# Attention written as slots: the scores matmul of a group is issued one place earlier in TensorE's order

## The chip, the cores and the metric

The kernel runs on one core of a Trainium2 chip. The metric is the device time of one execution in microseconds (us). The engines of the core are TensorE (PE in the profile, its weight loads PEld), VectorE (DVE), ScalarE (ACT), GpSimd (POOL) and SyncE (SP, which here only issues DMAs). Each engine works through its own instructions in the order in which they were written; engines wait for each other by semaphores.

## What is computed

Two layers, each an attention-like stage followed by a mixture of experts, on 16 sequences of 128 tokens with 128 features. The change lies in the first stage of the first layer:

```
q = (query @ Wq + bq)            # 16 heads of 8 features
k = (key @ Wk + bk);  v = (value @ Wv + bv)
score_prev = einsum('bhqd,bhkd->bhqk', q, k[:, :, :l1]) * SCALE
score_self = (q * k[:, :, l1:]).sum(-1) * SCALE
weights = softmax(concat([masked score_prev, score_self]))
attn = einsum('bhqk,bhkd->bhqd', weights[..., :-1], v[:, :, :l1]) + weights[..., -1:] * v[:, :, l1:]
out = attn @ Wo + bo
```

The result of each sequence goes through a router (the two best of 24 experts), and its rows are scattered to the experts' regions in memory. Then follow the experts, a masked pooling, and a second mixture of experts.

## The kernel before

The attention stage handles one sequence b after another, as a pipeline of 22 steps. Step i projects sequence i-1 (queries, keys, values), does the scores, the softmax and half of the values of sequence i-2, finishes the values of sequence i-3, does the output projection and the router's logits of sequence i-4, the router's picks of i-5 and the scatter of i-6. Steps 0 to 7 and 16 to 21 are written out, steps 8 to 15 are a loop. Each engine has its own `step` function, and the order of the lines in it is the order of that engine's queue.

The 16 heads of a sequence form four groups of four, and a group k passes through these stations:

- **Scores** (`scores`, L753, matmul L761): one 128x128 by 128x512 matmul on TensorE into one of two banks, `psA[k % 2]`. The first group of a sequence waits for the operands that GpSimd spreads over the heads: `kexp` (`expand`, L668, from `kA`) and the queries in `qexp` (L671, from `qb`).
- **Softmax**: VectorE takes the maximum (`below_maximum`, L1384, written mx below) and joins it with the own score (L1387 in odd groups, L1389 in even ones, written ntop). In even groups VectorE subtracts it (L1391) and ScalarE takes the exponential from SBUF (L1109); in odd groups ScalarE takes the exponential straight from the bank, with the maximum as bias (L1115).
- **Turn** (`turned_weights`, L763, L770): four transposes on TensorE, which wait for the exponential; ScalarE copies the result back (L1125).
- **Values** (`weighted_values`, L773, L783): eight small matmuls, which wait for that copy.

A step of TensorE has four slots. Before the change slot k holds the scores of group k, the turn of group k-1, the values of group k-2, and then a set of small matmuls, a different one in each slot:

- first slot: the transpose of a finished attention row (L797) and the value projections (L801, L802)
- second slot: the projections of query and key (L813 to L815) and the output projection, turned (L820)
- third slot: the transposes of the attention output (L836), the router's ranks (L841, L842) and the own score (L844, from `prod`)
- fourth slot: the transposes of the next input (L855, L856), the output projection (L862) and the router's logits (L863)

What the small matmuls feed: ScalarE's queries `qb` (L1162) and VectorE's `kA` (L1464) and `prod` (L1470) follow the second slot; VectorE's logits `lg` (L1439) and `rows` (L1443) follow the fourth. In VectorE's order `lg` and `rows` stand ahead of the maximum of group 0, and `kA` and `prod` ahead of the maximum of group 2. In ScalarE's order a copy of the finished values, oT (L1152, which waits for the values of the last group of a sequence, done in the second slot), stands ahead of the exponential of group 1, and that one ahead of `qb`.

Beside this, SyncE loads the next inputs and, with about 90% of the DMA engines' time, fills the experts' regions with blank rows and loads the experts' weights.

Of the kernel before, what the change touches and what calls it, by code (L numbers as in the profile page):

```python
# [51 lines left out]
def attention_moe_kernel(nc, a, out, xs0_dram, ys_dram, ys1_dram):  # L52
    ctx = ExitStack()
    with ctx:
# [330 lines left out]
        def result_banks(b):  # L385
            if known(b) and b >= B - 2:
                return psA[b % 2][:, 0:P], psA[b % 2][:, P:P + E0]
            return ps_a, ps_lg
# [25 lines left out]
        def known(i):  # L414
            return type(i) is int

        def active(i, lag):

            return not known(i) or 0 <= i - lag < B
# [5 lines left out]
        def atleast(eng, s, v):  # L425

            if not known(v) or v > 0:
                eng.wait_ge(s, v)
# [316 lines left out]
        def _(pe):  # L745
# [7 lines left out]
            def scores(i, p, j):  # L753

                if not active(i, 2):
                    return
                b = i - 2
                if j == 0:
                    pe.wait_ge(qexp_pool, b + 1)
                    pe.wait_ge(kexp_ready, b + 1)  # L760
                pe.matmul(psA[j % 2][:, :], qexp[p][:, j, :], kexp[p].rearrange("p g k -> p (g k)"), start=True, stop=True).then_inc(a_in_ps, 1)  # L761

            def turned_weights(i, g, lag):  # L763

                if not active(i, lag):
                    return
                b = i - lag
                pe.wait_ge(exp_done, 4 * b + (g + 1))
                for j in range(NJ):
                    m = pe.transpose(psT[g % 2][:, j * P:(j + 1) * P], ps[g % 2][:, j, :], ident[:, :])  # L770
                m.then_inc(pT_in_ps, 1)

            def weighted_values(i, q, g, lag):  # L773

                if not active(i, lag):
                    return
                b = i - lag
                pe.wait_ge(pT_ready, 4 * b + (g + 1))
                if g == 0:
                    pe.wait_ge(v_ready, b + 1)  # L780
                    atleast(pe, oT_ready, b)
                for t in range(NG):
                    m = pe.matmul(psO[32 * t:32 * (t + 1), (g // 2) * P:(g // 2 + 1) * P], v32[q][:, NJ * t + g, :],  # L783
                                  pT[g % 2][:, t * P:(t + 1) * P], start=(g % 2 == 0), stop=(g % 2 == 1))
                m.then_inc(pv_done, 1)

            def step(i, p, n):

                scores(i, p, 0)
                turned_weights(i, 3, 3)  # L790
                weighted_values(i, 1 - p, 2, 3)
                if active(i, 4):
                    pe.wait_ge(att_ready, i - 3)
                    if active(i, 1):
                        pe.wait_ge(x_read, i)
                    atleast(pe, aT_ready, i - 4)
                    pe.transpose(ps_att, att[p][:, :], ident[:, :]).then_inc(att_in_ps, 1)  # L797
                if active(i, 1):
                    pe.wait_ge(x_read, i)
                    atleast(pe, v_ready, i - 1)  # L800
                    pe.matmul(ps_v, xfT[1 - p][:, 0:P], wv[:, :], start=True, stop=True)  # L801
                    pe.matmul(ps_vs, xfT[1 - p][:, P:2 * P], wv[:, :], start=True, stop=True)  # L802


                scores(i, p, 1)
                turned_weights(i, 0, 2)
                weighted_values(i, 1 - p, 3, 3)
                if active(i, 1):
                    if known(i) and i == 1:
                        pe.wait_ge(cb_ready, 1)  # L810
                    atleast(pe, a_ready, i - 4)
                    atleast(pe, mid_read, i - 1)
                    pe.matmul(ps_q, wq[:, :], xfT[1 - p][:, P:2 * P], start=True, stop=True)  # L813
                    pe.matmul(ps_k, wk[:, :], xfT[1 - p][:, 0:P], start=True, stop=True)
                    pe.matmul(ps_ks, wk[:, :], xfT[1 - p][:, P:2 * P], start=True, stop=True).then_inc(kqv_in_ps, 1)  # L815
                if active(i, 4):
                    if known(i) and i == 4:
                        pe.wait_ge(w_rest, 16 * 8)
                    pe.wait_ge(attT_ready, i - 3)
                    pe.matmul(ps_aT, wo[:, :], attT[p][:, :], start=True, stop=True).then_inc(aT_in_ps, 1)  # L820


                scores(i, p, 2)
                turned_weights(i, 1, 2)
                weighted_values(i, p, 0, 2)
                if active(i, 1):
                    pe.wait_ge(prod_ready, i)
                elif i <= B + 2:
                    atleast(pe, a_ready, i - 4)
                m = None  # L830
                if active(i, 3):
                    pe.wait_ge(oT_ready, i - 2)
                    if known(i) and i == 3:
                        pe.wait_ge(pool_const, ORDER_CONSTS)
                    for k in range(2):
                        m = pe.transpose(ps_o[:, k * P:(k + 1) * P], oT[:, k * P:(k + 1) * P], order[:, :])  # L836
                if active(i, 5):
                    if known(i) and i == 5:
                        pe.wait_ge(pool_const, CONSTS)
                    pe.wait_ge(picks_ready, i - 4)  # L840
                    pe.matmul(ps_rank, before[:, :], picked[1 - p][:, :], start=True, stop=True)  # L841
                    m = pe.matmul(ps_tot, onesb[:, :], picked[1 - p][:, :], start=True, stop=True)  # L842
                if active(i, 1):
                    m = pe.matmul(ps_self, prod[:, :], ind[:, :], start=True, stop=True)  # L844
                if m is not None:
                    m.then_inc(mid_in_ps, 1)


                scores(i, p, 3)
                turned_weights(i, 2, 2)  # L850
                weighted_values(i, p, 1, 2)
                if active(i, 0):
                    atleast(pe, aT_ready, i - 3)
                    pe.wait_ge(s_in[p], 32 * (n + 1))
                    pe.transpose(ps_xf[:, 0:P], xin[p][:, :], ident[:, :])  # L855
                    pe.transpose(ps_xf[:, P:2 * P], fin[p][:, :], ident[:, :]).then_inc(x_in_ps, 1)  # L856
                if active(i, 4):
                    if not known(i) or i < B + 2:
                        pe.wait_ge(mid_read, i)
                    pe.wait_ge(aT_ready, i - 3)  # L860
                    rows_bank, logits_bank = result_banks(i - 4)
                    pe.matmul(rows_bank, attT[p][:, :], wo[:, :], start=True, stop=True)  # L862
                    pe.matmul(logits_bank, aT[p][:, :], gate0[:, :], start=True, stop=True).then_inc(y_in_ps, 1)  # L863

            pipeline(pe, step)


# [943 lines left out]
```

## Time and profile before

| | |
|---|---|
| median of 3 runs | 514.54 us (514.26 to 515.82) |
| profiled execution | 515.48 us, span 513.7 us |
| mean granted TensorE clock | 0.912 of full speed |
| busy over the span | PE 415.8 us (81%), DVE 304.8 (59%), ACT 236.8 (46%), POOL 225.8 (44%) |
| scores, 128 matmul passes | 70.7 us on PE |
| turns, 256 transposes | 41.5 us on PE, 19.8 us of idle ahead of them |
| maxima of the groups, 64 | 44.0 us on DVE, 13.5 us of idle ahead of them |

The busy share is a mean over stages with different limits. The attention stage fills about the first 218 us of the span; the first expert tile's matmuls begin at 232 us. In a timeline each row begins with the start and the duration in us; an "x2" row joins neighbouring instructions of the same kind, and the bracket at the end is the idle time of that engine just before, with what ended it.

### The profile page before, as it was taken

What the parts mean: (1) busy time and instruction counts of PE and PEld (TensorE: products, weight loads), DVE (VectorE), ACT (ScalarE), POOL (GpSimd) and SP (SyncE); (2) the same over time, 40 slices, a digit from 0 to 9 for tenths busy, and PEclk for the clock granted to TensorE, in tenths of its full rate; (3) what the DMA queues carried; (4) which work ended last, traced back from release to release, by engine and by line L of the source; (5) the groups of instructions that cost most, each with busy time, mean ns of one, the idle gap of its engine ahead of it and who ended that gap; (6) DMA issues with size and microseconds to landing.
All of it is one profiled execution on the core that took longest, in us unless ns stands there. A gap on an engine that the chain in (4) does not pass through costs nothing.

```text
span 513.7 us, 11389 instructions
## 1 busy us (share of the span) xinstructions
PE 415.8 (81%) x2728; PEld 286.0 (56%) x2729; DVE 304.8 (59%) x1224; ACT 236.8 (46%) x702; POOL 225.8 (44%) x260
## 2 busy tenths in 40 slices
PE   3588888898999999509999999448878989999940
PEld 2344445455555554308999999314664566777730
DVE  2558899788888888732333333234757426666634
ACT  1266656566766676315555555105633213343310
POOL 3336676243333343353444444364377503555540
PEclk9999998899999999758999999855969989999975
DMA  2006998779888999946667776140011121222207
GB/s 60 10 13 140 259 244 196 180 192 220 208 207 211 255 242 248 300 117 185 180 183 181 183 182 163 51 130 0 23 52 53 47 48 35 75 71 66 66 17 243
DMA packets 58356, 71.09 MB, mean 138 GB/s; under 512 B 8738, under 2 KB 34583, under 8 KB 58192
## 3 DMA queue, kind: packets, MB, share of 16 engines
q1 hardware_dynamic: 53008, 61.15, 47.5%
q0 software_dynamic: 4736, 8.47, 5.0%
q10 hardware_dynamic: 576, 1.06, 0.6%
q8 instruction: 14, 0.23, 0.2%
q14 instruction: 22, 0.18, 0.1%
HBM read 35.58 MB, written 36.37 MB: 140 GB/s over the span
## 4 chain that ended last, share of the span: by engine, by line
PE 42%; DVE 5%; DMA 4%; issue 2%; ACT 2%; POOLq 0%; POOL 0%; SPq 0%; DVEq 0%; ACTq 0%
PE bank L898 9%; PE bank L892 8%; PE bank L1059 6%; PE bank L1075 3%; PE bank L999 2%; PE bank L1074 2%; PE bank L1065 2%; PE bank L988 1%; PE bank L989 1%; PE bank L952 1%; PE bank L941 1%; PE bank L884 1%; PE bank L959 1%; DMA qexp<-layer_outputs 1%; PE bank L1054 1%
## 5 line engine op out<-in xcount | busy, mean ns | idle before, releaser
L1203 ACT ACTIVATE hT<-bank,w 128x128 f32<-128x128 f32 x176 | 50.6, 368 | 54.3 <-PE bank L892 54.1
L680 POOL DMA_INDIRECT expert_rows<-rows,slots x32 | 31.7, 989 | 96.0 <-DVE slots L1408 91.1
L761 PE MATMUL bank<-qexp 128*128 128x512 f32 x128 | 70.7, 635 | 0.8 <-POOL qexp L671 0.8
L692 POOL DMA_INDIRECT expert_outputs<-yb,idr x44 | 43.2, 983 | 54.3 <-DVE yb L1558 54.3
L770 PEld LDWEIGHTS bank<-ident,ps 128*128 128x128 f32 x256 | 28.5, 143 | 66.3 <-ACT ps L1109 38.4
L741 POOL DMA_INDIRECT layer_outputs<-w_all,idr x40 | 39.3, 983 | 52.1 <-DVE w_all L1755 48.5
L770 PE MATMUL bank<-ident,ps 128*128 128x128 f32 x256 | 41.5, 286 | 19.8 <-ACT ps L1109 13.8
L1125 ACT ACTIVATE pT<-bank 128x512 f32<-128x512 f32 x64 | 38.2, 597 | 38.3 <-PE bank L770 38.3
L1384 DVE TENSOR_REDUCE mx<-bank 128x4 f32<-128x512 f32 x64 | 44.0, 688 | 13.5 <-PE bank L761 10.2
L898 PE MATMUL bank<-w_all,hT 128*128 x352 | 49.5, 284 | 1.3 <-issue 0.6
L892 PE MATMUL bank<-xT,w 128*128 128x128 f32 x352 | 48.8, 283 | 1.0 <-DVE xT L1551 0.5
L898 PEld LDWEIGHTS bank<-w_all,hT 128*128 128x128 f32 x352 | 42.6, 191 | 6.6 <-issue 5.8
L892 PEld LDWEIGHTS bank<-xT,w 128*128 128x128 f32 x352 | 44.0, 197 | 2.9 <-issue 1.9
L731 POOL DMA_INDIRECT expert_rows<-rows,places x32 | 30.8, 961 | 23.8 <-DVE rows L1654 14.9
L1115 ACT ACTIVATE ps<-bank,ntop 128x128 f32<-128x128 f32 x128 | 36.5, 379 | 0.9 <-DVE ntop L1387 0.9
L1059 PE MATMUL bank<-wgu,w_all 128*128 x80 | 34.3, 510 | 2.3 <-DVE w_all L1738 2.3
L1297 ACT ACTIVATE aux<-bank 128x176 f32<-128x176 f32 x40 | 12.7, 317 | 47.1 <-PE bank L1059 47.1
L1109 ACT ACTIVATE ps<-ps 128x512 f32<-128x512 f32 x32 | 20.1, 629 | 29.2 <-DVE ps L1391 29.2
L668 POOL TENSOR_TENSOR qexp<-kA,rowmask 128x512 f32<-128x512 f32 x16 | 16.6, 1038 | 30.9 <-DVE kA L1464 29.7
L1550 DVE COPY number<-xt 128x1 uint32<-128x1 uint32 x45 | 6.9, 154 | 35.6 <-PE bank L884 35.6
L783 PE MATMUL bank<-pT,qexp 128*32 128x128 f32 x512 | 27.7, 289 | 0.1
L1557 DVE COPY idr<-number 128x1 uint32<-128x1 uint32 x44 | 6.8, 154 | 29.7 <-PE bank L898 29.7
(288 smaller groups left out, 894.2 us busy)
## 6 DMA issues: line engine op xcount, KB each, us to landing
expert_rows<-fill SPq DMA_DIRECT2D x64, 390.0 KB, 6.4
w<-in_L_ffn_w_dram SPq DMA_DIRECT2D x40, 258.0 KB, 2.9
w_all<-in_L_ffn_w_dram SPq DMA_DIRECT2D x24, 256.0 KB, 5.7
xt<-expert_rows SPq DMA_DIRECT2D x45, 65.0 KB
w_all<-expert_rows SPq DMA_DIRECT2D x40, 65.0 KB, 1.8
qexp<-expert_outputs SPq DMA_DIRECT2D x4, 512.0 KB, 4.1
qexp<-layer_outputs SPq DMA_DIRECT2D x4, 512.0 KB, 5.7
aux<-in_L_ffn_b_dram SPq DMA_DIRECT2D x1, 1536.0 KB
```

Source lines behind the costliest of these rows:

```text
L680: g.indirect_dma_start(xs0_dram, bass.IndirectOffsetOnAxis(ap=slots[p][:, k:k + 1], axis=0), rows[k][:, i - 6, :], None).then_inc(scattere ...
L692: g.indirect_dma_start(ys_dram, bass.IndirectOffsetOnAxis(ap=idr[r][:, 0:1], axis=0), yb[r][:, :], None, bounds_check=YS1 - 1, oob_is_err= ...
L741: g.indirect_dma_start(ys1_dram, bass.IndirectOffsetOnAxis(ap=idr1[r][:, 0:1], axis=0), yb1[r][:, :], None, bounds_check=YS1 - 1, oob_is_e ...
L761: pe.matmul(psA[j % 2][:, :], qexp[p][:, j, :], kexp[p].rearrange("p g k -> p (g k)"), start=True, stop=True).then_inc(a_in_ps, 1)
L770: m = pe.transpose(psT[g % 2][:, j * P:(j + 1) * P], ps[g % 2][:, j, :], ident[:, :])
L892: pe.matmul(banks[c][:, 0:P], w1[r][:, c * P:(c + 1) * P], xT[r % 2][:, :], start=True, stop=True).then_inc(hid_in_ps, 1)
L898: m = pe.matmul(banks[6 + r % 2][:, 0:P], hT[r % 2][:, c, :], w2_all[:, bass.ds(e, 1), c * P:(c + 1) * P].rearrange("p o d -> p (o d)"), s ...
L1059: pe.matmul(banks[2 + j % 2][:, 0:2 * F1], xT1[j % 2][:, :], wgu1[:, bass.ds(e, 1), :].rearrange("p o f -> p (o f)"), start=True, stop=Tru ...
L1115: m = s.activation(ps[1][:, t, :], psA[1][:, t * P:(t + 1) * P], ACT.Exp, bias=ntop[:, h:h + 1])
L1125: s.activation(pT[g % 2][:, :], psT[g % 2][:, :], ACT.Identity).then_inc(pT_ready, 1)
L1203: s.activation(hT[r % 2][:, c, :], banks[c][:, 0:P], ACT.Gelu, bias=w1[r][:, F0 + c:F0 + c + 1]).then_inc(gelu_done, 1)
L1384: cm.link(v.tensor_reduce(ofg(mx), view, AX_X, ALU.max, negate=True))
```

## The change

In each of the four slots of TensorE's step the turn now comes first, and the scores come second and belong to the group after the one of before: group k-1 is turned, then group k+1 is scored, then the values of group k-2 and the small matmuls follow. The last slot of a step so scores group 0 of the next sequence. No other engine's order is changed, and no instruction is added or left out. The turn of group k-1 waits for its exponential, which has read bank `psA[(k+1) % 2]`, so the bank is free when the scores of group k+1 are written.

```
             def step(i, p, n):
-                scores(i, p, 0)
                 turned_weights(i, 3, 3)
+                scores(i, p, 1)
                 weighted_values(i, 1 - p, 2, 3)
...
-                scores(i, p, 1)
                 turned_weights(i, 0, 2)
+                scores(i, p, 2)
                 weighted_values(i, 1 - p, 3, 3)
...
-                scores(i, p, 2)
                 turned_weights(i, 1, 2)
+                scores(i, p, 3)
                 weighted_values(i, p, 0, 2)
...
-                scores(i, p, 3)
                 turned_weights(i, 2, 2)
+                scores(i + 1, 1 - p, 0)
                 weighted_values(i, p, 1, 2)
```

## Rows read from the trace of the kernel before

**Rows 1.** Busy time by stage (start:end, length, engines, granted clock, DMA share, GB/s):

```profile
29.17:64.44 35.27, 30.28 (x229) 16.94 (x229) 26.74 (x73) 22.87 (x67) 18.74 (x19) 1.00 0.60 151
64.44:104.95 40.51, 34.55 (x244) 20.45 (x244) 34.92 (x112) 23.49 (x69) 22.12 (x21) 0.92 0.83 209
104.95:195.23 90.28, 83.41 (x648) 48.84 (x648) 75.36 (x297) 62.01 (x184) 31.97 (x32) 1.00 0.89 219
195.23:205.00 9.77, 9.10 (x67) 4.53 (x67) 8.54 (x35) 7.04 (x20) 2.02 (x2) 1.00 0.96 251
```

**Rows 2.** Timeline of one settled step, 118.9 to 130.5 us:

```profile
118.99 0.69 DVE L1384 TENSOR_REDUCE mx<-bank 128x4 f32<-128x512 f32 x1 [0.24 <-ACT ps L1115]
...
119.92 0.69 DVE L1391 TENSOR_TENSOR ps<-bank,ntop 128x512 f32<-128x512 f32 x1
...
120.56 1.02 PE L761 MATMUL bank<-qexp 128*128 128x512 f32 x2
...
121.42 0.60 PE L770 MATMUL bank<-ident,ps 128*128 128x128 f32 x4
...
121.95 0.42 PE L783 MATMUL bank<-pT,qexp 128*32 128x128 f32 x8
...
122.86 0.39 PE L815 MATMUL bank<-xfT,wk 128*128 128x128 f32 x2
122.89 1.15 ACT L1115 ACTIVATE ps<-bank,ntop 128x128 f32<-128x128 f32 x4
...
123.89 0.41 ACT L1162 ACTIVATE qb<-bank,cbias 128x128 f32<-128x128 f32 x1
...
124.58 0.35 DVE L1464 SCALAR_TENSOR_TENSOR kA<-bank,valid 128x128 f32<-128x128 f32 x1
...
124.85 0.34 DVE L1470 SCALAR_TENSOR_TENSOR prod<-bank,cself,qb 128x128 f32<-128x128 f32 x1
125.08 1.03 POOL L668 TENSOR_TENSOR qexp<-kA,rowmask 128x512 f32<-128x512 f32 x1
...
125.83 0.32 DVE L1389 TENSOR_TENSOR ntop<-mx,nself 128x4 f32<-128x4 f32 x1
126.08 1.03 POOL L671 TENSOR_TENSOR qexp<-qb,headmask 128x512 f32<-128x512 f32 x1
126.18 0.69 DVE L1391 TENSOR_TENSOR ps<-bank,ntop 128x512 f32<-128x512 f32 x1
...
127.58 0.66 PE L770 MATMUL bank<-ident,ps 128*128 128x128 f32 x4 [0.68 <-ACT ps L1109]
...
128.17 0.43 PE L783 MATMUL bank<-pT,qexp 128*32 128x128 f32 x8
...
129.16 1.10 PE L761 MATMUL bank<-qexp 128*128 128x512 f32 x2
...
129.36 0.18 DVE L1439 TENSOR_TENSOR lg<-bank,gate0bB 128x24 f32<-128x24 f32 x1 [0.23 <-PE bank L863]
129.48 0.49 DVE L1443 TENSOR_TENSOR rows<-bank,boB 128x128 f32 x2
...
130.39 0.69 DVE L1384 TENSOR_REDUCE mx<-bank 128x4 f32<-128x512 f32 x1 [0.43 <-ACT ps L1115]
```

**Rows 3.** Timeline of an early step, 48.5 to 51 us:

```profile
48.68 0.40 ACT L1162 ACTIVATE qb<-bank,cbias 128x128 f32<-128x128 f32 x1
...
49.17 0.35 DVE L1470 SCALAR_TENSOR_TENSOR prod<-bank,cself,qb 128x128 f32<-128x128 f32 x1 [0.60 <-issue]
...
49.74 1.04 POOL L671 TENSOR_TENSOR qexp<-qb,headmask 128x512 f32<-128x512 f32 x1
...
50.16 0.64 DVE L1389 TENSOR_TENSOR ntop<-mx,nself 128x4 f32<-128x4 f32 x1
```

**Rows 4.** Timeline, the tail of the stage, 222 to 226 us:

```profile
223.08 0.17 DVE L1408 CAST slots<-slotf 128x2 uint32<-128x2 f32 x1 [3.36 <-DMA expert_rows<-rows,slots]
```

**Rows 5.** Timeline, a turn after a long idle, 91 to 93 us:

```profile
91.98 0.93 PE L770 MATMUL bank<-ident,ps 128*128 128x128 f32 x4 [1.55 <-ACT ps L1109]
```

More of the change, by code:

```diff
@@ L787, in step @@
             def step(i, p, n):
-                scores(i, p, 0)
                 turned_weights(i, 3, 3)
+                scores(i, p, 1)
                 weighted_values(i, 1 - p, 2, 3)
@@ L802, in step @@
                     pe.matmul(ps_vs, xfT[1 - p][:, P:2 * P], wv[:, :], start=True, stop=True)
-                scores(i, p, 1)
                 turned_weights(i, 0, 2)
+                scores(i, p, 2)
                 weighted_values(i, 1 - p, 3, 3)
@@ L820, in step @@
                     pe.matmul(ps_aT, wo[:, :], attT[p][:, :], start=True, stop=True).then_inc(aT_in_ps, 1)
-                scores(i, p, 2)
                 turned_weights(i, 1, 2)
+                scores(i, p, 3)
                 weighted_values(i, p, 0, 2)
@@ L846, in step @@
                     m.then_inc(mid_in_ps, 1)
-                scores(i, p, 3)
                 turned_weights(i, 2, 2)
+                scores(i + 1, 1 - p, 0)
                 weighted_values(i, p, 1, 2)
```

## The prediction

> **What bounds the kernel now.** I read the busy times by stage first, then the timeline of one settled step, then single spots. From 104.95 to 195.23 us eight steps run at full clock in 90.28 us, 11.29 us each; TensorE is busy 83.41 us of it and VectorE 75.36 us [rows 1]. Neither is full by that count, so the step has to be followed in time. I count from the first maximum, mx0, at 118.99 us, taken as 0; the next mx0 is at 11.40 [rows 2].
>
> The reader is to see a ring between VectorE and TensorE. VectorE goes from mx0 to the subtraction of group 2 (at 7.19) almost without a pause. ScalarE's exponential follows, and the turn of group 2 starts 1.40 after the subtraction, at 8.59, having waited 0.68 for it. Then come the values, the small matmuls of the fourth slot and the scores of the next group 0. From here two branches lead back to VectorE. One is the logits: `lg` starts at 10.37, 1.78 after the turn, and VectorE had waited 0.23 for it. The other is the scores: they start at 10.17 and mx0 follows 1.23 later, after another wait of 0.43. (The bracket names an ACT instruction, whose end falls at the same moment; mx0 of group 0 doesn't need that one, but the scores.) So VectorE sets the pace from mx0 to the subtraction, TensorE from the turn to mx0, and the scores' branch is the later of the two. VectorE loses 0.66 us a step there.
>
> **The change part by part.** Each turn is still followed by the same matmuls; the scores alone move, from the end of the small matmuls to directly behind the turn. One scores matmul holds TensorE for 0.86 us (120.56 to the turn at 121.42 [rows 2]). So every score comes earlier, and every values matmul and small matmul comes 0.86 later behind its turn. What that buys and costs:
>
> Gain: mx0 no longer waits for its scores. That is 0.24 to 0.43 us a step and no more, since elsewhere in this step no maximum has a wait in front of it: the scores are there before VectorE comes to them.
>
> Cost 1, the logits. They come 1.78 + 0.86 = 2.64 us after the turn of group 2. VectorE takes them, then `rows` (done 0.61 after `lg` starts: 129.36 to 129.97), and only then mx0. So mx0 starts 3.25 after the turn, where it was 2.81 (127.58 to 130.39): 0.44 us later in every step that has logits. The wait that goes (scores) is replaced by a longer one right ahead of it in VectorE's queue.
>
> Cost 2, the queries. The chain is turn of group 0, values of the last group, oT, exponential of group 1, `qb`, `prod`. After the change the turn of group 0 starts as soon as its exponential allows, at 0.93 + 1.40 = 2.33 (subtraction at 119.92, and the same 1.40 as from the other subtraction to its turn). Values 0.59 after a turn that waited (127.58 to 128.17), plus 0.86: 3.78. The exponential of group 1 begins 0.94 after the values (121.95 to 122.89), at 4.72; `qb` 1.00 later, at 5.72; `prod` 0.49 after `qb` begins where it has to wait for it (48.68 to 49.17 [rows 3]), at 6.21. VectorE is there at 5.86 as now, so it waits 0.35. `kA` is ahead of that and isn't late: its key projection (L815) starts 0.91 after the values, at 4.69, ends 0.39 later at 5.08, and `kA` starts at 5.59.
>
> Cost 3, GpSimd. ntop of group 2 starts 0.98 after `prod` (124.85 to 125.83). Today that is 6.84, inside GpSimd's `kexp` (6.09 to 7.12): the row lasts 0.32 us instead of 0.17 and ends 0.04 after `kexp` does. In the early step ntop starts inside the queries' spreading (49.74 to 50.78), lasts 0.64 us and ends 0.02 after it [rows 3]. So a 128x4 ntop is held while GpSimd's tensor operation runs. After the change ntop starts at 6.21 + 0.98 = 7.19. `kexp` hasn't moved, since `kA` hasn't, so GpSimd's second operation has begun at 7.09 and runs to 8.12. ntop is held to its end, and the subtraction starts at 8.12 + 0.07 = 8.19 instead of 7.19.
>
> The Trainium skill has the rule for this on the page "SBUF — State Buffer", section "Who interferes with whom": a VectorE instruction with two SBUF inputs and a GpSimd instruction that reads SBUF exclude each other, the one that comes first holds the shared ports to its end, and the other stands still. The two holds in the rows agree with it. By the rule coming 0.1 us after the start of the second operation costs its full length, which speaks against this change; without it the subtraction would start at 7.19 + 0.20 = 7.39.
>
> Sum of a settled step: subtraction 8.19, turn 9.59, logits 12.23, next mx0 12.84. Against 11.40 that is 1.44; I take 1.4. Bounds: 0.63 if ntop gets in ahead of GpSimd's second operation (subtraction 7.39, turn 8.79, mx0 12.04); the margin for that is 0.10 us here, and the starts vary by 0.17 between neighbouring steps, so it may happen in some. Upwards: ntop could lose another turn of 1.03.
>
> What costs nothing: scores of the next group 0 now wait for `kexp` and the spread queries in the fourth slot, ahead of the values, the input transposes and the logits. The queries are spread by 8.12, the scores come at about 9.59 + 0.49, so 1.9 us of cover. Inputs are transposed 0.86 later, and SyncE's next load waits for that; the input is needed two steps on, so nobody waits. The third slot's matmuls come 0.86 later too; VectorE reads them after its late subtraction. The other queues keep their order.
>
> Now over the stage. Eight settled steps [rows 1]: 8 x 1.4 = 11.2. The first three (29.17 to 64.44): `prod` waits for `qb` already [rows 3] and ntop already comes after GpSimd's second operation, so only the 0.86 is added: 2.6. The three between (64.44 to 104.95) run 13.5 us each, with holds by GpSimd and some time at a lower clock; between 0.86 and 1.4 each, I take 1.1: 3.3. If those stalls happened not to come again, 40.51 - 3 x 11.29 = 6.6 us would be given back; if they come more often, as much is lost. The last step (195.23 to 205.00) has no queries to project: 0.4. Together 17.5 us.
>
> Tail: before the plan of the experts VectorE waits 3.36 us for a scatter to land [rows 4], in a stretch where SyncE's weight loads, issued back to back since 172 us, still fill the DMA engines. Those loads start with the last input load, which by then is late by 2.6 + 3.3 + 5 x 1.4 = 12.9 us; the attention behind it is late by 17.5. The loads are 4.6 us further ahead, and most of that wait can go: between 0 and 3.4, I take 3.
>
> So 515.48 + 17.5 - 3.0 = 530.0 for the profiled execution (span 513.7, 1.8 around it). The median of the runs is 0.9 lower: forecast 529.0 us.
>
> **The rivals.**
>
> - *ntop gets in first.* The three early steps, the three after them and the eight settled ones cost 0.86, 0.86 and 0.63 each: 2.6 + 2.6 + 5.0 + 0.4 - 3.0 = 7.6, 522 us. For it: a margin of 0.10 us. Against it: nothing in VectorE's own order is ahead of today's time, and the wait for `qb` alone uses up more than the margin.
> - *TensorE's clock falls.* Ahead of the turn of group 2 the scores no longer fill the wait. The exponential of group 1 ends at 4.72 + 1.15 = 5.87; its turn, the scores and the start of the values take 1.45 from there, and I estimate 0.9 for values and small matmuls, so the third slot ends near 8.2. The turn comes at 9.59: TensorE idles some 1.3 us. After an idle of 1.55 us the turn at 91.98 took 0.93 instead of 0.66 [rows 5], in a stretch with a mean clock of 0.92; after 0.68 it didn't [rows 2]. (The Trainium skill, page "TensorE: Matmul & The Clock Gate", section "What's actually happening", has the slow clock as the default, released by activity; the rows agree in direction.) A fall in a step costs up to the 13.5 - 11.29 = 2.2 us of the stretch with such falls. In all eight settled steps: 529 + 18 = 547 us.
> - *Faster: the scores' lateness is all that counts.* If the logits reach VectorE in time after all (place: VectorE's first wait of a step; price: the 0.24 to 0.43 us that mx0 waits now, over 14 steps some 5 us), 510 us. It decides where the logits come less than 0.4 us later than today. For it: TensorE turns less often on an unready exponential, so the whole ring could slide forward. Against it: VectorE waits for `lg` already now, and its order hasn't changed.
> - *No change.* The loss is given back by the stalls between 64 and 105 us (6.6) and the tail (3.4), with the smaller of the settled costs: 515 us.
>
> **How the numbers follow.** Forecast, ntop held in most settled steps: 0.52, own range 523 to 536. ntop first: 0.21. Clock: 0.14. Faster: 0.07. No change: 0.06. The range 517 to 542 leaves out the faster case, most of the no-change one and the upper part of the clock case. A difference of 0.3%, 1.5 us, is what a measurement of this kernel can tell from none. Faster by more than that 0.07, within it 0.06, slower 0.87, as the cases stand.
>
> **What would show it.** In a settled step of the changed kernel: a period near 12.7 us; a wait of about 1.1 us ahead of `lg` and none ahead of mx0; `prod` waiting some 0.35 us; ntop of group 2 lasting 0.9 to 1.0 us, with its end at the end of GpSimd's second operation; TensorE idle 1.2 us ahead of the turn of group 2. The wait at 223 us of before should be shorter. The prediction is wrong if settled steps take 11.3 us or less, if the logits don't wait, or if `qb` is ready before VectorE comes to `prod`.

## The result: 2.6% slower, and the profile after

The changed kernel takes 527.67 us (median of 9 runs, 526.28 to 529.81), the kernel before in the same comparisons 514.4 us. The ratio is 1.0259, 95% interval 1.0238 to 1.028. The forecast was 529.0 us. The profiled execution took 526.97 us, with a span of 525.2 us against 513.7.

The busy times of the same stages as in [rows 1], of the kernel after (start:end, length, engines, granted clock, DMA share, GB/s):

```profile
28.58:66.16 37.58, 30.45 (x228) 17.15 (x228) 26.76 (x74) 23.21 (x67) 19.36 (x24) 1.00 0.58 148
66.16:106.86 40.70, 33.31 (x244) 19.24 (x244) 34.17 (x112) 23.89 (x69) 22.12 (x21) 0.96 0.79 198
106.86:207.80 100.94, 85.21 (x648) 49.89 (x649) 80.42 (x297) 62.90 (x184) 31.96 (x32) 1.00 0.82 204
207.80:217.97 10.17, 8.32 (x59) 4.21 (x59) 7.73 (x29) 6.46 (x20) 2.03 (x2) 1.00 0.94 280
```

Against [rows 1] the first three steps grew by 2.31 us, the middle three by 0.19, the eight settled ones by 10.66 and the last by 0.40. So the place of the loss is the settled step: 12.62 us instead of 11.29, at full clock in both. TensorE runs the same matmuls in it (648 records in both): of the 10.66 us, 8.86 are more idle time on TensorE and 1.80 more busy time (85.21 us instead of 83.41).

One settled step of the kernel after, from its timeline. The first maximum of this step stands at 122.62, the next one at 135.37:

```profile
122.62 0.68 DVE L1384 TENSOR_REDUCE mx<-bank 128x4 f32<-128x512 f32 x1
...
128.24 0.40 ACT L1162 ACTIVATE qb<-bank,cbias 128x128 f32<-128x128 f32 x1
...
128.71 1.04 POOL L668 TENSOR_TENSOR qexp<-kA,rowmask 128x512 f32<-128x512 f32 x1
128.74 0.35 DVE L1470 SCALAR_TENSOR_TENSOR prod<-bank,cself,qb 128x128 f32<-128x128 f32 x1 [0.18 <-ACT qb L1162]
...
129.02 0.69 DVE L1384 TENSOR_REDUCE mx<-bank 128x4 f32<-128x512 f32 x1
...
129.70 1.03 POOL L671 TENSOR_TENSOR qexp<-qb,headmask 128x512 f32<-128x512 f32 x1
129.75 1.01 DVE L1389 TENSOR_TENSOR ntop<-mx,nself 128x4 f32<-128x4 f32 x1
...
130.79 0.69 DVE L1391 TENSOR_TENSOR ps<-bank,ntop 128x512 f32<-128x512 f32 x1
...
132.20 0.66 PE L770 MATMUL bank<-ident,ps 128*128 128x128 f32 x4 [1.26 <-ACT ps L1109]
...
134.84 0.18 DVE L1439 TENSOR_TENSOR lg<-bank,gate0bB 128x24 f32<-128x24 f32 x1 [1.10 <-PE bank L863]
134.96 0.49 DVE L1443 TENSOR_TENSOR rows<-bank,boB 128x128 f32 x2
...
135.37 0.68 DVE L1384 TENSOR_REDUCE mx<-bank 128x4 f32<-128x512 f32 x1
```

Three things are to be seen. `prod` now waits for `qb`. ntop of group 2 begins 0.05 us behind GpSimd's second operation (129.75 against 129.70) and takes 1.01 us instead of the 0.32 of [rows 2]; it ends when that operation ends, and the subtraction and TensorE's turn come late with it. And VectorE waits 1.10 us for the logits, while the maximum behind them no longer waits for its scores. Over the whole kernel the page says the same in two rows: TensorE's idle time ahead of turns rose from 19.8 to 35.0 us, VectorE's ahead of maxima fell from 13.5 to 5.7:

```profile
L770 PE MATMUL bank<-ident,ps 128*128 128x128 f32 x256 | 42.4, 289 | 35.0 <-ACT ps L1109 18.7
...
L1384 DVE TENSOR_REDUCE mx<-bank 128x4 f32<-128x512 f32 x64 | 43.9, 686 | 5.7 <-PE bank L761 5.4
```

### The profile page after: what moved, and what is told of

Read it like the earlier page. It is cut to its first block, busy times and chain, and to the rows that moved or that the text cites. A ratio compares the mean times of both kernels' runs of the same rounds, so it can differ in the third digit from the quotient of the medians.

```text
span 525.2 us, 11385 instructions
## 1 busy us (share of the span) xinstructions
PE 417.1 (79%) x2728; PEld 287.5 (55%) x2729; DVE 308.4 (59%) x1224; ACT 238.8 (45%) x702; POOL 226.6 (43%) x260
## 4 chain that ended last, share of the span: by engine, by line
PE 41%; DVE 5%; DMA 4%; issue 2%; ACT 1%; POOLq 0%; POOL 0%; SPq 0%; DVEq 0%; ACTq 0%
PE bank L898 8%; PE bank L892 8%; PE bank L1059 6%; PE bank L1075 3%; PE bank L999 2%; PE bank L1074 2%; PE bank L1065 2%; PE bank L988 1%; PE bank L989 1%; PE bank L952 1%; PE bank L884 1%; PE bank L959 1%; DMA qexp<-expert_outputs 1%; PE bank L1054 1%; DMA qexp<-layer_outputs 1%
## 5 line engine op out<-in xcount | busy, mean ns | idle before, releaser
L761 PE MATMUL bank<-qexp 128*128 128x512 f32 x128 | 68.0, 614 | 1.3 <-POOL qexp L671 1.3
L770 PEld LDWEIGHTS bank<-ident,ps 128*128 128x128 f32 x256 | 27.3, 142 | 44.2 <-ACT ps L1109 24.1
L783 PEld LDWEIGHTS bank<-pT,qexp 128*32 128x32 f32 x512 | 10.1, 108 | 47.6 <-ACT pT L1125 47.2
```

## The experiments

In the first four runs one part of the change is undone, or one wait added to it. The theory is the one of the prediction: two separate costs, the logits behind the turn of group 2, and the queries' chain, which brings ntop behind GpSimd's second operation.

**Scores of group 2 back**

```
                 turned_weights(i, 0, 2)
-                scores(i, p, 2)
                 weighted_values(i, 1 - p, 3, 3)
...
                     pe.matmul(ps_aT, ...)
+                scores(i, p, 2)
```

> The scores of group 2 go back behind the projections in the second slot; the three other scores stay where the change put them. Theory (two separate costs: the logits come 0.86 us later, and the queries' chain comes later and pushes ntop of group 2 behind GpSimd's second operation): the queries' projections follow the values again, prod doesn't wait, ntop of group 2 is held only to the end of GpSimd's first operation, and the subtraction of group 2 comes about 7.2 us after the first maximum instead of 8.1. The logits still make VectorE wait about 1.1 us. Settled step 12.6 - 0.85 = 11.75 us, total 518 to 521 us. Rival 1 (the logits alone cost): settled step stays near 12.6, total 527. Rival 2 (the queries alone cost): settled step 11.3 or less, total 513 to 515.

Measured: 518.52 us, ratio to before 1.0074 (1.0047 to 1.01). In its settled step (timeline) `prod` waits for nothing, ntop ends with the first of GpSimd's operations again, and the logits still come late:

```profile
126.14 0.34 DVE L1470 SCALAR_TENSOR_TENSOR prod<-bank,cself,qb 128x128 f32<-128x128 f32 x1
...
126.38 1.04 POOL L668 TENSOR_TENSOR qexp<-kA,rowmask 128x512 f32<-128x512 f32 x1
...
127.12 0.32 DVE L1389 TENSOR_TENSOR ntop<-mx,nself 128x4 f32<-128x4 f32 x1
...
131.52 0.18 DVE L1439 TENSOR_TENSOR lg<-bank,gate0bB 128x24 f32<-128x24 f32 x1 [1.10 <-PE bank L863]
```

The eight settled steps take 92.91 us, 11.61 each. What is left over 11.29 is the logits' cost, 0.33 a step.

**Scores of the next group 0 back**

```
                 turned_weights(i, 2, 2)
-                scores(i + 1, 1 - p, 0)
                 weighted_values(i, p, 1, 2)
...
                     pe.matmul(logits_bank, ...)
+                scores(i + 1, 1 - p, 0)
```

> The scores of the next sequence's group 0 go back to the end of the fourth slot, behind the logits; the three other scores stay where the change put them. Theory: the logits come 1.78 us after the turn again, so the wait ahead of lg falls from 1.1 to some 0.2 us and mx0 waits for its scores again (0.2 to 0.4); prod still waits, and ntop of group 2 is still held about 1 us by GpSimd's second operation. Settled step 12.6 - 0.4 = 12.2 us, total 522 to 525 us. Rival 1 (the logits alone cost): 11.3 us a step, total 513 to 515. Rival 2 (the queries alone cost): 12.6, total 527.

Measured: 523.45 us, ratio 1.0171 (1.0145 to 1.0197). The settled steps take 98.19 us, 12.27 each. The mirror image of the last run:

```profile
127.42 0.35 DVE L1470 SCALAR_TENSOR_TENSOR prod<-bank,cself,qb 128x128 f32<-128x128 f32 x1 [0.22 <-ACT qb L1162]
...
128.35 1.04 POOL L671 TENSOR_TENSOR qexp<-qb,headmask 128x512 f32<-128x512 f32 x1
...
128.43 0.98 DVE L1389 TENSOR_TENSOR ntop<-mx,nself 128x4 f32<-128x4 f32 x1
...
132.63 0.18 DVE L1439 TENSOR_TENSOR lg<-bank,gate0bB 128x24 f32<-128x24 f32 x1 [0.24 <-PE bank L862]
...
133.66 0.69 DVE L1384 TENSOR_REDUCE mx<-bank 128x4 f32<-128x512 f32 x1 [0.43 <-ACT ps L1115]
```

Neither rival (the logits alone, the queries alone) fits the two runs.

**Both back.** Both edits above; only the scores of groups 1 and 3 stay ahead of the values.

> Scores of group 2 and of the next group 0 both back in their old places; only those of groups 1 and 3 stand ahead of the values. Theory: neither cost is left, and the two that stay ahead hand VectorE nothing that it waits for: settled step 11.2 to 11.35 us, total 513 to 516 us, no difference from the kernel before. Rival (moving any scores ahead of the values costs, by making the values, the transposed row and the third slot late): a settled step of 11.5 or more, total above 517.

Measured: 515.41 us (10 runs), ratio 1.002 (1.0004 to 1.0037), within what I call no change. The settled steps take 90.05 us against 90.28. So the loss, but for a rest of at most 0.4%, sits in two of the four moved scores. Undone one at a time they give back 9.15 (group 2) and 4.22 us (group 0), together 13.4; undone together 12.26.

**GpSimd's second operation behind ntop.** The changed kernel and one wait:

```
                 pool.wait_ge(qb_ready, i)
+                if active(i, 2):
+                    pool.wait_ge(chain_m, 7 * (i - 2) + 5)     # ntop of group 2 is done
                 g.tensor_tensor(qexp[1 - p]...
```

> The changed kernel with one wait more: GpSimd starts its second operation of a step (the spread of the queries) only when VectorE has done ntop of group 2. All scores stay ahead. Theory (the 0.95 to 1.02 us that ntop takes are a hold by that operation): ntop takes about 0.2 us again, the subtraction of group 2 comes 0.8 us earlier, the spread queries end some 0.3 us later and nobody waits for them. prod still waits 0.2 and lg still 1.1 us. Settled step 12.6 - 0.8 = 11.8 us, the first steps gain about 0.5 each, total 518 to 521 us. Rival (ntop waits for its operands and GpSimd's end only falls at the same moment): ntop stays near 1 us or the time turns up ahead of it, settled step 12.6, total 527.

Measured: 516.48 us, ratio 1.0046 (1.0029 to 1.0064), 11 us less than the changed kernel. Its settled step (two lines were added, so ntop is L1391 and the second operation L673) and its first three stages:

```profile
134.81 0.35 DVE L1472 SCALAR_TENSOR_TENSOR prod<-bank,cself,qb 128x128 f32<-128x128 f32 x1 [0.28 <-ACT qb L1164]
...
135.79 0.17 DVE L1391 TENSOR_TENSOR ntop<-mx,nself 128x4 f32<-128x4 f32 x1
...
136.10 1.04 POOL L673 TENSOR_TENSOR qexp<-qb,headmask 128x512 f32<-128x512 f32 x1 [0.38 <-DVE ntop L1391]
...
140.04 0.18 DVE L1441 TENSOR_TENSOR lg<-bank,gate0bB 128x24 f32<-128x24 f32 x1 [0.64 <-PE bank L865]
```

```profile
29.26:65.01 35.75, 30.45 (x228) 17.14 (x228) 24.07 (x72) 23.20 (x67) 18.52 (x25) 1.00 0.58 147
65.01:101.90 36.89, 31.93 (x243) 18.70 (x243) 31.52 (x115) 23.94 (x69) 23.41 (x22) 1.00 0.89 221
101.90:196.56 94.66, 85.19 (x648) 49.86 (x648) 74.57 (x296) 63.21 (x184) 32.31 (x32) 1.00 0.86 215
```

ntop takes 0.17 us with the same operands, and it comes 0.98 us behind `prod`, as in the changed kernel (1.01 there): the 1.01 us that it lasted there were a hold by GpSimd's operation, not a late input. The settled step falls to 11.83 us, as expected. The total fell below the expected 518 to 521, because the middle three steps fell too, from 40.70 to 36.89 us, with their clock full. The wait ahead of `lg` is 0.64 and not 1.1, since VectorE now reaches `lg` later: it waits 0.37 us for the third slot's matmuls on the way.

**The same wait in the kernel before.** The last run left open whether those middle holds belong to the change.

> The kernel before with the wait of the last run alone: GpSimd's second operation of a step starts when VectorE has done ntop of group 2. All scores in their old places. Theory (ntop is held by GpSimd's operations, and the 2.74 and 1.51 us of two ntops between 64 and 105 us are such holds, behind which TensorE idles and its clock falls): the first three steps gain about 0.45 each, the middle three (40.5 us) some 3 to 5 together, with the clock full there, the settled steps 0 to 0.15 each (ntop still comes inside the first operation). Total 507 to 511 us. Rival (the middle steps are slow for another reason, a scatter or the DMA's load): the middle three stay above 39.5 us, total 512 to 514.

Measured: 509.56 us, ratio 0.9916 (0.9886 to 0.9947): faster than the kernel before.

```profile
29.24:62.74 33.50, 30.28 (x228) 16.93 (x228) 25.09 (x74) 22.93 (x67) 18.52 (x25) 1.00 0.58 152
62.74:98.87 36.13, 31.66 (x243) 18.33 (x243) 32.59 (x112) 23.54 (x69) 23.43 (x22) 1.00 0.91 229
98.87:189.20 90.33, 83.40 (x648) 48.85 (x648) 75.39 (x297) 62.12 (x184) 32.37 (x32) 1.00 0.89 224
```

The middle three steps lose 4.38 us and the first three 1.77; the settled ones, where ntop came ahead of the second operation already, lose nothing. So the holds in the first six steps were there before the change. With the wait in both kernels the change still costs 516.48 - 509.56 = 6.9 us (6.5 if each is taken against the runs of before beside it, 514.59 and 514.19); so of its 13 us, by subtraction, about half are the logits and the late queries by themselves, and about half the hold.

**Logits first.** If VectorE waits for the logits and then for the next scores, these should follow the turn at once, and the values of group 1 can come last. Beside the fourth slot, the scores of group 1 stand between the values and the small matmuls of the first slot; the scores of groups 2 and 3 are in their old places.

```
                 turned_weights(i, 2, 2)
-                scores(i + 1, 1 - p, 0)
-                weighted_values(i, p, 1, 2)
-                ... input transposes
                 ... output projection and logits
+                scores(i + 1, 1 - p, 0)
+                ... input transposes
+                weighted_values(i, p, 1, 2)
```

> Fourth slot in another order: turn of group 2, output projection and logits, scores of the next group 0, input transposes, values of group 1. First slot: turn, values, scores of group 1, small matmuls. Scores of groups 2 and 3 in their old places. Theory (VectorE waits only for the logits and the next scores; whatever stands between the turn of group 2 and those sets the period, and the values of group 1 can wait): lg comes 1.0 to 1.2 us after the turn instead of 1.78, VectorE no longer waits ahead of lg or mx0 and is bound by its own queue: settled step 10.7 to 11.0 us, total 507 to 511. Rival (the late values of group 1 make the next turn or oT late and cost what is gained): settled step 11.2 to 11.6, total 513 to 517.

Measured: 515.04 us (10 runs), ratio 1.0028 (1.0004 to 1.0052): no gain, where I had expected some 5 us. The settled steps take 91.31 us, 11.41 each, and neighbours alternate between 11.03 and 11.64 us. These numbers are the ones expected of the rival, that the late values of group 1 cost what is gained; the timeline points elsewhere, and the run after this one tells the two apart. Two neighbouring steps:

```profile
123.31 1.04 POOL L668 TENSOR_TENSOR qexp<-kA,rowmask 128x512 f32<-128x512 f32 x1
...
124.05 0.32 DVE L1389 TENSOR_TENSOR ntop<-mx,nself 128x4 f32<-128x4 f32 x1
...
127.28 0.17 DVE L1439 TENSOR_TENSOR lg<-bank,gate0bB 128x24 f32<-128x24 f32 x1
...
134.95 1.04 POOL L671 TENSOR_TENSOR qexp<-qb,headmask 128x512 f32<-128x512 f32 x1
...
135.07 0.94 DVE L1389 TENSOR_TENSOR ntop<-mx,nself 128x4 f32<-128x4 f32 x1
```

The logits no longer make VectorE wait in the first of the two. But VectorE is now early, `prod` waits for `qb` by 0.28 us in every second step, and ntop there falls 0.12 us behind the start of GpSimd's second operation: the same hold.

**Logits first, and GpSimd's second operation behind ntop**

> Both edits of the two runs beside it: logits and the next scores right behind the turn of group 2, and GpSimd's second operation behind ntop of group 2. Theory: the two gains lie in different places (VectorE's wait at the start of a step; ntop's hold in the first six steps) and add up: settled step 10.7 to 10.9 us, early and middle steps as in the run with the wait alone or faster, total 502 to 506 us. Rival (the added wait makes the spread queries late for scores that now come earlier): settled step 11.2 or more, total above 509.

Measured: 506.7 us, ratio 0.986 (0.9827 to 0.9892), 0.7 above the expected range and the best kernel of this study. The settled step takes 87.32 / 8 = 10.92 us:

```profile
97.83:185.15 87.32, 82.26 (x648) 50.15 (x648) 74.04 (x297) 62.02 (x184) 32.30 (x32) 1.00 0.91 225
```

TensorE is busy 82.26 of these 87.32 us. The values of group 1 are as late here as in the run above (2.11 us after the turn of group 2 in the steps compared: 137.45 to 139.56 there, 141.65 to 143.76 here), so it was the hold, not they, that ate the gain there. Against the runs of before beside them (514.19 us) the two edits alone were worth 0.9 us of loss and 4.6 of gain, together 7.5 of gain: the order of TensorE pays only once the hold is gone.

## Why the prediction came out, and which term was mis-sized

**The gain** (mx0 no longer waits for scores): seen, and only as a shift of the wait to `lg`.

**Cost 1, the logits.** `lg` starts 2.64 us after the turn (132.20 to 134.84), as worked out; mx0 0.53 later instead of 0.61. Undoing that part alone gives back 0.34 us a settled step (12.62 to 12.27), where 0.44 stood in the sum.

**Cost 2, the queries.** Counted from mx0 at 122.62, `qb` starts at 5.62 (predicted 5.72) and `prod` at 6.12 (6.21). The wait ahead of `prod` is 0.18 us in this step and 0.27 in its neighbour, not 0.35: the step was sized some 0.1 us too large.

**Cost 3, GpSimd.** ntop at 7.13 (7.19), GpSimd's second operation at 7.08 (7.09), the subtraction at 8.17 (8.19), the turn at 9.58 (9.59), mx0 at 12.75 (12.84). ntop takes 0.95 to 1.02 us in all settled steps but the last: it came behind the start of that operation each time, by 0.05 us here and by 0.03 to 0.11 in these seven steps, where 0.10 had been worked out (in the last by 0.32, and it takes 0.73). The run with the wait shows that the hold is the cause. The Trainium skill, page "SBUF — State Buffer", section "Who interferes with whom", adds that a VectorE instruction with at most one SBUF input, outside the two-port modes, doesn't contend with GpSimd; the trace agrees: the maximum at 129.02, which reads PSUM, takes its usual 0.69 us beside GpSimd's first operation.

**Sum of the settled steps.** 10.66 us were measured for 11.2 predicted; the first three cost 2.31 for 2.6, the last 0.40 for 0.4.

**The middle three steps** are the term that failed: +3.3 was predicted, +0.19 came. I had taken 0.86 to 1.4 per step and the return of the stalls for a matter of chance. From one turn of group 2 to the next the three steps take 14.05, 13.49 and 12.97 us before and 14.06, 13.88 and 12.76 after. In the first two it matters with which GpSimd operation ntop ends. Timelines of the first of these steps, before and then after:

```profile
74.30 2.74 DVE L1389 TENSOR_TENSOR ntop<-mx,nself 128x4 f32<-128x4 f32 x1
...
75.98 1.03 POOL L652 TENSOR_TENSOR poolbias<-prebias,is_pre 128x512 f32<-128x512 f32 x1
```

```profile
76.80 1.98 DVE L1389 TENSOR_TENSOR ntop<-mx,nself 128x4 f32<-128x4 f32 x1
...
77.70 1.04 POOL L652 TENSOR_TENSOR poolbias<-prebias,is_pre 128x512 f32<-128x512 f32 x1
```

Before, ntop starts in GpSimd's first operation and is held through the second and third, to 77.04. After, it starts in the second and is held to the end of the same third one, 78.78. Its lateness costs nothing there. In the second step ntop ends with the second operation in both kernels (1.51 us before, 0.75 after). In the third it ends with the first one before (0.17 us) and with the second after (0.77 us), and yet the step is 0.21 us shorter: a stretch of lower clock is gone there. Busy times of 14 us each, before and after (the clock is the third number from the end):

```profile
91.00:105.00 14.00, 12.06 (x82) 7.12 (x82) 10.36 (x44) 8.38 (x24) 4.00 (x4) 0.88 0.75 190
```

```profile
91.00:105.00 14.00, 12.18 (x95) 6.82 (x94) 11.16 (x40) 8.72 (x25) 5.22 (x6) 1.00 0.81 195
```

With the added wait in both kernels, and the clock full in both, the change costs 0.02 us in the first two of these steps together (12.49 and 12.24 us without the change, 12.49 and 12.26 with it) and 0.74 in the third (11.40 and 12.14). So 0.86 was no floor for the first two. One reason can be read: in VectorE's queue `sm` (two operands, as ntop) stands just ahead of `lg`, and in the first two middle steps, beside GpSimd's operations for the pooling's bias, it lasts 0.95 to 1.18 us, where it takes 0.17 in the third. The late logits hide behind it. In the first middle step of the changed kernel `lg` doesn't wait:

```profile
68.36 0.95 DVE L1506 TENSOR_TENSOR sm<-mm,nself 128x16 f32<-128x16 f32 x1
...
69.23 0.17 DVE L1439 TENSOR_TENSOR lg<-bank,gate0bB 128x24 f32<-128x24 f32 x1
```

It is not the whole reason, since `sm` is held as long in the step before these too; the rest stays open. No run moved the pooling's bias or changed the clock alone.

**Tail.** 3.0 us were to come back. The wait of [rows 4] is 0.39 us now:

```profile
233.84 0.17 DVE L1408 CAST slots<-slotf 128x2 uint32<-128x2 f32 x1 [0.39 <-DMA expert_rows<-rows,slots]
```

The last sequence's `lg` starts 13.87 us later than before (216.58 to 230.45), the first load of the experts' tiles 11.13 later (227.87 to 239.00): 2.7 came back. The reason fits too: SyncE's last input load starts 9.53 us later (162.87 to 172.40), so the loads behind it are 4.3 us further ahead of the attention, where 4.6 had been worked out.

**The rivals.** *ntop first* fell: in none of the eight settled steps did it get in ahead of the second operation. *The clock falls* fell too: TensorE idles 1.17 to 1.27 us ahead of the turn of group 2, but the granted clock of the settled stretch is 1.00, and the turn behind 1.26 us of idle took its usual 0.66. *Faster* fell on the 1.10 us ahead of `lg`. *No change* had one point right, that the middle takes up part of the loss, but its 0.2 us of growth there gave back only what I had added by estimate.

The total was 3.0 us high on the profiled execution (530.0 for 526.97): 3.1 from the middle, 0.8 from the settled and first steps, 0.6 from a start that came earlier (28.58 against 29.17), and 1.5 the other way, from the last sequence's steps (nothing was put down for them, and they grew by 13.87 - 12.97 = 0.9) and the tail and the rest of the span. Against the median it was only 1.3 us high (529.0 for 527.67), since the profiled execution lay 0.7 below the median this time and 0.9 above it before: that part of the agreement is luck.

## What to carry to other kernels

A matmul that is moved up one place makes everything behind it late by its length; before moving it, list who waits for what it now passes. Follow each of these through the engines' own queues to the first place where something is held by another engine: a delay of 0.1 us there can cost a whole foreign instruction, and one wait that orders the two can be worth more than the move. Where such a hold already exists, a delay up to its end is free.

## What the runs showed of the hardware beyond what was expected

- A waiting VectorE instruction doesn't always get in when GpSimd's operation ends and the next one follows at once. In settled steps of before it did (ntop at 125.83, 0.32 us, [rows 2]); at 74.30 it lost two such changes in a row and took 2.74 us, and 2.74 or 2.75 us stood there in the runs with scores 2 back, with both back and with the logits first. What decides it stays open; no run was made to tell.
- Here the hold cost more than its length where TensorE waits behind it: the wait in the kernel before made ntop 1.70 and 0.88 us shorter in the first two middle steps (2.74 to 1.04 and 1.51 to 0.63, still held by GpSimd's first operation), but the middle three steps 4.38 us shorter, and their mean granted clock 1.00 instead of 0.92. Whether the clock fell because of the idle time alone wasn't tried by itself.
